# First convolution of a fused image block: rows split over the partition halves, images split over the columns of the array, loads from two queues

## The edit

The partitions of `xb` now hold the 64 channels of one image twice: its even rows (d = 0) on the lower 64 partitions, its odd rows (d = 1) on the upper ones. The images of a pair, e = 0 and 1, lie one behind the other. Two taps remain (the column parities), each with weights of 128 x 64, and image e writes to partitions e*64 to e*64+63 of the bank, that is, it uses 64 columns of the array. There are 2 taps x 2 images = 4 matmuls for a chunk, as before. A load is cut into 512 KB, 64 partitions x 16 rows of 512 bytes; SyncE issues those of the even rows and ScalarE those of the odd rows. The statistics, their chain and the weights follow the new layout.

```diff
-        xb = sb("xb", [P, 2, PIX])
+        xb = sb("xb", [P, 2, 2, HALF])
...
+        def load(eng, n, e, k, d):
+            rows = x[bass.ds((2 * n + e) * C, C), :].rearrange("c (i d w) -> d c i w", d=2, w=W)
+            per = H2 // SPLIT
+            eng.dma_start(xb[d * C:(d + 1) * C, n % 2, e, k * SPART:(k + 1) * SPART]
+                          .rearrange("p (i w) -> p i w", w=W),
+                          rows[d, :, k * per:(k + 1) * per, :]).then_inc(x_in[n % 2][e][k], 16)
...
-            for i in range(1, PAIRS // 2):
-                for q in range(2):
-
-                    sp.wait_ge(conv_done, ((i - 1) * 2 + q + 1) * CHUNKS)
-                    load(i, q)
+            for n in range(2, PAIRS):
+                sp.wait_ge(conv_done, (n - 1) * CHUNKS)
+                for e in range(2):
+                    for k in range(SPLIT):
+                        load(sp, n, e, k, 0)
...
+                for e in range(2):
+                    for k in range(XCH):
+                        if k % (XCH // SPLIT) == 0:
+                            dve.wait_ge(x_in[q][e][k // (XCH // SPLIT)], 32 * (n // 2 + 1))
+                        last = nc.vector.bn_stats(x_stats[:, e, k, :], xb[:, q, e, k * CHUNK:(k + 1) * CHUNK])
...
+                for e in range(2):
+                    last = nc.vector.tensor_scalar(scaled[:, q, e, :, :], haar[:, :, :], rstd[:, 1, e:e + 1], None,
+                                                   ALU.mult)
...
-                    for t in range(TAPS):
-                        last = nc.tensor.matmul(bank[u % 4][:, :], scaled[:, q, t, :],
-                                                xv[:, t // 2, t % 2, k * ROWS2:(k + 1) * ROWS2, :],
-                                                start=(t == 0), stop=(t == TAPS - 1))
+                    for t in range(2):
+                        for e in range(2):
+                            xv = xb[:, q, e, :].rearrange("p (i j b) -> p b i j", j=W2, b=2)
+                            last = nc.tensor.matmul(bank[u % 4][e * C:(e + 1) * C, :], scaled[:, q, e, t, :],
+                                                    xv[:, t, k * ROWS2:(k + 1) * ROWS2, :],
+                                                    start=(t == 0), stop=(t == 1))
...
         @block.scalar
         def _(act):
+            for n in range(2):
+                for e in range(2):
+                    for k in range(SPLIT):
+                        load(act, n, e, k, 1)
             act.wait_ge(eps_set, 1)
             for n in range(PAIRS):
                 q = n % 2
                 act.wait_ge(var_done, n + 1)
-                nc.scalar.activation(rstd[:, 0:1], bank[7][:, 1:2], ACT.Sqrt, bias=epst[:, 0:1])\
+                nc.scalar.activation(rstd[:, 0, :], bank[7][:, 2:4], ACT.Sqrt, bias=epst[:, 0:1])\
                     .then_inc(std_ready, 1)
...
+                if n + 2 < PAIRS:
+                    for e in range(2):
+                        for k in range(SPLIT):
+                            load(act, n + 2, e, k, 1)
```

More of the change, by code:

```diff
@@ L117, in stem @@
          z, z_stats, pw1, pw2, c2, par, mat, pcol, matrix, bank):
-    QUART = 4
-    QPIX = PIX // QUART
-    XCH = PIX // CHUNK
+    SPLIT = 4
+    HALF = PIX // 2
+    SPART = HALF // SPLIT
+    XCH = HALF // CHUNK
     with ExitStack() as ctx:
@@ L124, in sb @@
             return ctx.enter_context(nc.sbuf_tensor(name, shape, dt))
-        xb = sb("xb", [P, 2, PIX])
+        xb = sb("xb", [P, 2, 2, HALF])
         c1, mix = (z[:, PAIRS - 1, n * BANDS * P:(n + 1) * BANDS * P].rearrange("p (n m) -> p n m", m=P)
                    for n in range(2))
[L130 to L136, removed]
+        haar = sb("haar", [P, 2, C])
+        scaled = sb("scaled", [P, 2, 2, 2, C])
+        group = sb("group", [P, P])
+        x_stats = sb("x_stats", [P, 2, XCH, BNF])
+        mv = sb("mv", [P, 2, 2])
+        dev = sb("dev", [P, 2, 2])
+        gmean = sb("gmean", [P, 2, 2])
+        rstd = sb("rstd", [P, 2, 2])
         zbias = sb("zbias", [P, 2])
@@ L141, in stem @@
         mid_in = sem("mid_in")
-        x_in = [[sem(f"x_in{n}_{k}") for k in range(QUART)] for n in range(2)]
+        x_in = [[[sem(f"x_in{n}_{e}_{k}") for k in range(SPLIT)] for e in range(2)] for n in range(2)]
         eps_set = sem("eps_set")
         haar_step = sem("haar_step")
+        group_ready = sem("group_ready")
         dve_step = sem("stem_dve_step")
@@ L159, in stem @@
         block = ctx.enter_context(nc.Block())
+        def load(eng, n, e, k, d):
[4 more added lines that the diff above has]
+                          rows[d, :, k * per:(k + 1) * per, :]).then_inc(x_in[n % 2][e][k], 16)
         @block.sync
         def _(sp):
[L163 to L168, removed]
+            load(sp, 0, 0, 0, 0)
             sp.dma_start(c1[:, :, :], w_c1).then_inc(consts_in, 16)
@@ L171, in _ @@
             sp.dma_start(mat[:, :, :], mats).then_inc(consts_in, 16)
[L172 to L175, removed]
+            for e in range(2):
+                for k in range(1 - e, SPLIT):
+                    load(sp, 0, e, k, 0)
+            for e in range(2):
+                for k in range(SPLIT):
+                    load(sp, 1, e, k, 0)
             sp.dma_start(pw1[:, :], w_pw1).then_inc(mid_in, 16)
@@ L190, in _ @@
             dve.wait_ge(consts_in, 48)
[L191 to L197, removed]
@@ L198, in _ @@
-            dve.wait_ge(haar_step, 2)
[L199 to L205, removed]
-                for k in range(CHUNKS):
-                    dve.wait_ge(z_done, (i * 2 + q) * CHUNKS + k + 1)
-                    nc.vector.bn_stats(z_stats[:, bass.ds((i * 2 + q) * CHUNKS + k, 1), :],
-                                       z[:, bass.ds(i * 2 + q, 1), k * CHUNK:(k + 1) * CHUNK])
@@ L211, in pair @@
[L211 to L216, removed]
+            nc.vector.tensor_tensor(group[:, :], matrix(M_SEL0), matrix(M_SEL1), ALU.add).then_inc(haar_step, 1)
+            for d in range(2):
+                half = slice(d * C, (d + 1) * C)
+                ll, lh, hl, hh = (c1[half, n, half] for n in range(BANDS))
+                op = ALU.subtract if d else ALU.add
+                nc.vector.tensor_tensor(mix[half, 0, 0:C], ll, lh, op)
+                last = nc.vector.tensor_tensor(mix[half, 1, 0:C], hl, hh, op)
@@ new lines, in _ @@
+            last.then_inc(haar_step, 1)
+            dve.wait_ge(haar_step, 2)
+            nc.vector.tensor_scalar(group[:, :], group[:, :], 0.5, None, ALU.mult).then_inc(group_ready, 1)
+            nc.vector.tensor_scalar(mix[:, 0:2, 0:C], mix[:, 0:2, 0:C], 0.5, None, ALU.mult).then_inc(haar_step, 1)
+            dve.wait_ge(haar_step, 3)
+            nc.vector.tensor_tensor(haar[:, 0, :], mix[:, 0, 0:C], mix[:, 1, 0:C], ALU.add)
+            nc.vector.tensor_tensor(haar[:, 1, :], mix[:, 0, 0:C], mix[:, 1, 0:C], ALU.subtract).then_inc(haar_step, 1)
@@ new lines, in z_statistics, with pair @@
+            def z_statistics(n):
+                for k in range(CHUNKS):
+                    dve.wait_ge(z_done, n * CHUNKS + k + 1)
+                    nc.vector.bn_stats(z_stats[:, bass.ds(n * CHUNKS + k, 1), :],
+                                       z[:, bass.ds(n, 1), k * CHUNK:(k + 1) * CHUNK])
+            def pair(n):
+                q = n % 2
+                for e in range(2):
[3 more added lines that the diff above has]
+                        last = nc.vector.bn_stats(x_stats[:, e, k, :], xb[:, q, e, k * CHUNK:(k + 1) * CHUNK])
@@ L217, in pair @@
                 last.then_inc(dve_step, 1)
                 dve.wait_ge(dve_step, n * LINKS + 1)
-                nc.vector.bn_aggr(mv[:, :], x_stats[:, :, :]).then_inc(mv_ready, 1)
+                nc.vector.bn_aggr(mv[:, 0, :], x_stats[:, 0, :, :])
+                nc.vector.bn_aggr(mv[:, 1, :], x_stats[:, 1, :, :]).then_inc(mv_ready, 1)
                 dve.wait_ge(dev_done, n + 1)
-                nc.vector.tensor_copy(gmean[:, q:q + 1], bank[7][:, 0:1])
-                nc.vector.tensor_tensor(dev[:, 0:1], mv[:, 0:1], bank[7][:, 0:1], ALU.subtract)\
+                nc.vector.tensor_copy(gmean[:, q, :], bank[7][:, 0:2])
@@ L224, in pair @@
+                nc.vector.tensor_tensor(dev[:, 0, :], mv[:, :, 0], bank[7][:, 0:2], ALU.subtract)\
                     .then_inc(dve_step, 1)
                 dve.wait_ge(dve_step, n * LINKS + 2)
-                nc.vector.scalar_tensor_tensor(out=dev[:, 1:2], in0=dev[:, 0:1], scalar=dev[:, 0:1],
-                                               in1=mv[:, 1:2], op0=ALU.mult, op1=ALU.add).then_inc(var_ready, 1)
+                for e in range(2):
+                    last = nc.vector.scalar_tensor_tensor(out=dev[:, 1, e:e + 1], in0=dev[:, 0, e:e + 1],
+                                                          scalar=dev[:, 0, e:e + 1], in1=mv[:, e, 1:2],
+                                                          op0=ALU.mult, op1=ALU.add)
@@ L228, in pair @@
+                last.then_inc(var_ready, 1)
                 dve.wait_ge(std_ready, n + 1)
```

(32 more changed lines are left out.)

## What the kernel has to compute

```python
x: (8, 64, 128, 128)
def _gn(v, G=32, eps=1e-05):          # groups of 2 channels, over both and all pixels
    ...
def haar_dwt(x):                      # x00, x01, x10, x11: pixel (row parity, column parity)
    ll = (x00 + x01 + x10 + x11) * 0.5
    lh = (x00 + x01 - x10 - x11) * 0.5
    hl = (x00 - x01 + x10 - x11) * 0.5
    hh = (x00 - x01 - x10 + x11) * 0.5
def _L0_conv_ref(x, ...):
    ll, lh, hl, hh = haar_dwt(x)
    h = jnp.concatenate([ll, lh, hl, hh], axis=1)
    h = gelu(batchnorm(conv1x1(h, w_c1, b_c1), bn1_g, bn1_b))
    ...
x = x + _L0_conv_ref(_gn(x), ...)
x = x + _L1_conv_ref(_gn(x), ...)     # four sweeps, line after line
```

## Where the time went without the edit

| what | value |
|---|---|
| median of three runs | 3249.05 us |
| span of the profiled execution | 3248.6 us (its core is the only one) |
| PE busy in the span | 2833.8 us (87%) |
| DVE busy in the span | 1934.5 us (60%) |
| the convolution's matmuls, L267 | 256 instructions, 122.0 us busy |
| statistics of x, L216 | 128 instructions, 76.6 us busy |
| statistics of z, L208 | 32 instructions, 20.1 us busy |
| moving banks to z, L284 | 32 instructions, 22.0 us busy |
| loads of x, L165, L168, L173 | 16 of 2048 KB, median 16.9 us from issue to landing |

### Its profile

How to read it: one execution, slowest core, us unless ns; L and a number is a source line. 1 busy time by engine, 2 the same in 40 slices (tenths; PEclk the granted TensorE clock), 3 DMA queues, 4 the chain that set the end, 5 groups by cost and what they waited for, 6 DMA issues and landing times. The chain is left out here.

```text
span 3248.6 us, 59497 instructions
## 1 busy us (share of the span) xinstructions
PE 2833.8 (87%) x21626; PEld 2546.0 (78%) x21626; DVE 1934.5 (60%) x4965; ACT 666.8 (21%) x1502; POOL 509.1 (16%) x315
## 2 busy tenths in 40 slices
PE   5968696554599999999999996999999999999980
PEld 2423282221599999999999996999999999999980
DVE  6657798999544444456666664444444466666661
ACT  1164223222500055520000000310355500000000
POOL 0065146777000000000000224000000000000410
PEclk9988898776799999999999998999999999999995
DMA  6300004777960000000000153861000000000428
GB/s 272 154 16 0 26 1 115 209 207 207 273 96 6 0 0 0 0 0 0 0 0 0 17 87 97 254 137 29 0 0 0 0 0 0 0 0 0 77 34 198
DMA packets 445717, 204.17 MB, mean 63 GB/s; under 512 B 274928, under 2 KB 439024, under 8 KB 439408
## 3 DMA queue, kind: packets, MB, share of 16 engines
q1 hardware_dynamic: 445680, 203.75, 24.3%
HBM read 136.59 MB, written 67.11 MB: 63 GB/s over the span
## 5 line engine op out<-in xcount | busy, mean ns | idle before, releaser
L973 PE MATMUL bank<-line,taps 128*128 128x128 f32 x20320 | 2274.8, 274 | 43.6 <-DVE line L1008 41.9
L973 PEld LDWEIGHTS bank<-line,taps 128*128 128x128 f32 x20320 | 2273.8, 191 | 44.5 <-DVE line L1008 42.4
L996 DVE SCALAR_TENSOR_TENSOR line<-bank,y 128x128 f32<-128x128 f32 x2032 | 676.1, 333 | 1058.0 <-PE bank L973 1054.8
L998 DVE SCALAR_TENSOR_TENSOR y<-bank,y 128x128 f32 (+1 forms) x1520 | 566.4, 373 | 0.0
L857 POOL TENSOR_TENSOR y<-y,res 128x1024 f32<-128x1024 f32 x50 | 124.5, 2530 | 2226.8 <-DVE y L998 2122.1
L953 ACT ACTIVATE y<-fresh 64x128 f32 (+1 forms) x1024 | 325.4, 318 | 654.0 <-DVE fresh L998 648.0
L655 PE MATMUL bank<-z,c 128*128 128x512 f32 x256 | 173.8, 844 | 115.1 <-ACT g L691 112.2
L655 PEld LDWEIGHTS bank<-z,c 128*128 128x128 f32 x256 | 67.3, 274 | 220.8 <-ACT g L691 152.7
L942 ACT ACTIVATE y<-y,gn_bias,gn_scale x128 | 93.7, 802 | 677.7 <-DMA y<-x_rows 676.3
L998 DVE SCALAR_TENSOR_TENSOR fresh<-bank,y 128x128 f32<-128x128 f32 x512 | 143.8, 281 | 0.0
L772 DVE SCALAR_TENSOR_TENSOR x<-fly,xc 128x512 f32<-128x512 f32 x96 | 128.8, 1393 | 12.1 <-POOL fly L719 12.1
(11 more groups left out here) (129 smaller groups left out, 995.7 us busy)
## 6 DMA issues: line engine op xcount, KB each, us to landing
xb<-in_x SPq DMA_DIRECT2D x16, 2048.0 KB, 16.9
xc<-in_x SPq DMA_DIRECT2D x32, 1024.0 KB, 5.8
x_rows<-x SPq DMA_DIRECT2D x64, 512.0 KB, 7.9
y<-x_rows SPq DMA_DIRECT2D x32, 1024.0 KB, 8.1
res<-x_rows SPq DMA_DIRECT2D x512, 64.0 KB, 2.7
out<-y SPq DMA_DIRECT2D x128, 256.0 KB, 4.9
taps<-in_kern SPq DMA_DIRECT2D x1, 1280.0 KB, 5.5
mat<-in_mats SPq DMA_DIRECT2D x1, 384.0 KB, 7.7
```

The lines of the kernel that those rows point to most:

```text
L973: last = nc.tensor.matmul(sums(c, sweep, parity), taps[:, sweep * SHIFTS + d, :], line[:, c, :, d:d + W2], start=(d == 0), stop=(d == SHIF ...
L996: nc.vector.scalar_tensor_tensor(out=inner(line, c), in0=sums(c, sweep, parity), scalar=0.0, in1=src, op0=ALU.max, op1=ALU.add).then_inc(l ...
L998: nc.vector.scalar_tensor_tensor(out=dst, in0=sums(c, sweep, parity), scalar=0.0, in1=src, op0=ALU.max, op1=ALU.add).then_inc(y_ready[c], 1)
```

## Timing with the edit

The kernel needs nearly the same time, 0.47% more.

| | before | after |
|---|---|---|
| median of four runs | 3250.09 us | 3266.32 us |
| lowest to highest | 3248.82 to 3251.84 us | 3260.73 to 3267.45 us |
| ratio, with its 95% interval | | 1.0047 (1.0035 to 1.0059) |
| span of the profiled execution | 3248.6 us | 3265.4 us |
| last statistics of z end at | 170.75 us | 185.96 us |

The spans differ by 16.8 us. The changed stage ends 185.96 - 170.75 = 15.2 us later, so 15.2 of the 16.8 us lie in it. Nearly all of the other 1.6 us come before the loads of the sweeps: these begin 859.42 - 186.30 = 673.1 us behind the first instruction of the next stage, where before it was 842.67 - 171.09 = 671.6 us.

What follows compares the result with a forecast made beforehand. TensorE bound the first convolution; halved, the stage would follow VectorE, gaining 28 us. Slower loads and ScalarE standing at issues take it back: 15 us later to 8 us earlier, about 7 us more, 3256 us, range 3228 to 3285.

Steps and rivals of the forecast that it cites:

- the column halves overlap and halve the convolution: First convolution: matmuls drive 64 columns each, neighbours on different halves; if these overlap, about 16 us a pair instead of 31.63.
- an issue stands when its queue is full, and the square roots wait for it: ScalarE's 16 load issues, 3.9 us each, free it near 54 us; later it stands some 20 us before a square root.
- The forecast of 7 us more: Whole kernel: expected between a stage end 15 us later at 270 GB/s and 8 us earlier at 348 GB/s.
- the short pieces slow the transfer: Loads of x: pieces of 512 bytes instead of 16 KB lower the rate from 376 to 270 GB/s, 31 us a pair.
- the kernel takes about 3233 us if ScalarE does not stand: Strongest way to the other side: ScalarE's queue takes loads without stopping it; at 270 GB/s the stage ends near 154 us.

## Review

### Why the prediction was right in its main steps and short in its size

The main cause of the measured outcome: ScalarE issues half of the loads of x and stands at them, 52.2, 23.1 and 23.4 us, while VectorE waits 45.6 us in all (4.6 before) for square roots that only ScalarE makes. The issues for a later pair start only when a convolution is done, and the next convolution needs the square root behind them, so the two lengths add up: 16.7 us of convolution, 23.1 of issues and 1.5 of chain, 41.4 us from the first start to the second, where it was 34.7 before. That takes back what the halved convolutions gave. With the same loads on the same queues, but ScalarE's issues spread between its other work, the kernel took 3253.8 us instead of 3266.3, and these waits fell to 5.2 us.

Beneath it lies a second cause: a load into 64 partitions moves half as many bytes in the same time as one into 128. With nothing changed but its loads cut into 64 partitions, the kernel before took 43 us more. In the changed kernel with the issues spread, VectorE waits 33.6 us for loads, where it waited 0.6 us before the change, and the kernel is no faster than before. No run had the new layout at the full rate, so how much each cause takes by itself is not shown.

- **That the column halves overlap and halve the convolution** was right: 16.25 to 17.24 us a pair instead of 29.05 to 31.63. The four float32 matmuls of a chunk take 1.80 us instead of 3.60. With weights padded to 128 columns, so that the halves cannot be used side by side, the two convolutions read took 30.7 and 31.8 us and the kernel 3313.8 us. The Trainium skill, TensorE: Matmul & The Clock Gate, section Part 3: Packing small matmuls, says that matmuls at different tile positions of the array run at the same time. The trace agrees, with 66.6 us of covered time for 256 instructions against 122.0.

- **That an issue stands when its queue is full, and the square roots wait for it** was right, and with sizes close to the forecast: ScalarE free near 54 us (52.9), later held some 20 us (23.1 and 23.4), convolutions at 59, 99, 139 and 169 us (55.8, 97.2, 138.6, 167.3), the end of the first stage near 185 us (186.0). That it is the number of pieces that makes an issue long is borne out: with 64 pieces in a load instead of 1,024 (a kernel that pairs other rows and so has another result) the same 16 issues took 10.3 us instead of 52.2, and the kernel 3249.9 us.

- **The forecast of 7 us more** is the term that was mis-sized. The prediction walked through the stage twice: with loads at 270 GB/s it ended 15 us later, at 348 GB/s 8 us earlier, and the time was put between the two. The stage came out 15.2 us later and the kernel 16.2 us slower, since the measured rate, 290 GB/s, lies near the first. The rows that supported 348 GB/s were loads of 1 KB pieces into all 128 partitions, a shape that the change does not have. The remaining 1.6 us of the 16.8 in the profile lie in the next stages, which the forecast left out.

- **That the short pieces slow the transfer**, to 270 GB/s, named the wrong main cause, and that the rate came out near it, at 290, was in part luck. The kernel before, with its loads cut into 64 partitions and its pieces left at 16 KB, fell from 431 to 211 GB/s and took 3293.0 us. Pieces of 8 KB into 64 partitions moved 218 GB/s from one queue; those of 512 bytes 189. So from one queue the partitions cost the factor of two, and the pieces some 13% on top of it; the second queue brought part of it back. The Trainium skill, DMA: Bandwidth & Descriptors, section Rules for kernel authors, advises against two transfers to disjoint partition halves and says "Use one 128-partition transfer". The runs agree, 431 against 211. The Trainium skill, DMA: Bandwidth & Descriptors, section The descriptor swizzle, has partitions 0 to 63 of a 128-partition transfer written through one half of the ports and the rest through the other. By that, one half at a time would give 431 / 2 = 216 GB/s (an estimate), and 211 and 218 were measured from one queue. The Trainium skill, DMA: Bandwidth & Descriptors, section Rules for kernel authors, also says that the two halves serialize when they come from two engines. Here two queues moved 290 GB/s where one moved 189, so the measurement decides that a second queue does bring something for such transfers, though not the full rate.

- **That the kernel takes about 3233 us if ScalarE does not stand** was too good. Every way of freeing it that was tried also had the slower transfer: all loads from SyncE 189 GB/s and 3288.2 us; the same in pieces of 8 KB 218 GB/s and 3263.5 us; pieces of 8 KB on both queues 242 to 259 GB/s and 3249.9 us; the odd rows from GpSimd 173 to 212 GB/s and 3295.7 us; the issues spread, 170 to 274 GB/s in many windows, and 3253.8 us. With 512-byte pieces, the only engine tried that kept the second queue full at 290 GB/s is the one whose square roots are needed. Whether 3233 us would be reached at a steady 290 GB/s stays open.

### What to carry to other kernels

Before splitting a tensor over the two partition halves, price its loads: a transfer into 64 partitions ran at half the rate of one into 128 (211 against 431 GB/s), and that alone cost the kernel before 43 us. If the layout needs the halves, do not expect the second queue to repair it: two queues moved 290 GB/s at best. Do not put loads of many small pieces on an engine whose next instruction others wait for: read the length of one issue, 3.5 us against 0.4, multiply by their number, and compare with when that engine is next needed. When a kernel is bound by one engine, halving that engine's work gains only down to the next limit, and a change that moves the work and the loads together has to be walked pair by pair.

### What the runs showed that was not expected

- The rate of loads into 64 partitions depends on how many queues bring the two halves: with 512-byte pieces 189 GB/s from one, 290 from two; with 8 KB pieces 218 and 242 to 259. On two queues the short pieces were the faster ones; why is not settled.
- An issue on GpSimd took 0.8 us and did not stand, and its loads went out in packets of 3.6 KB instead of 0.5 KB, but the queue beside it was held for up to 21.2 us and the two together moved 204 to 212 GB/s at first.
- The matmuls after the stage are dearer although nothing in them changed: the depthwise ones covered 96.4 us instead of 94.7. That is about the 1.5 us that these stages became longer. In the first 10 us of these matmuls the granted clock was 0.71 of full speed and 17 of them ran, where before it was 0.79 and 19 ran. TensorE had done next to nothing for about 10 us ahead of them in both kernels, but from 80 to 160 us it was busy 34.8 us at a granted clock of 0.71, and before 76.7 us at 0.96; that this is the reason was not tried.
